# A graph and mixture-of-experts kernel: node rows normalised in two halves, chunk counts taken with the ones stationary, and the opening of the row steps rearranged

**Trace summary.** How to read it: one execution, slowest core, us unless ns; L and a number is a source line. 1 busy time by engine, 2 the same in 40 slices (tenths; PEclk the granted TensorE clock), 3 DMA queues, 4 the chain that set the end, 5 groups by cost and what they waited for, 6 DMA issues and landing times. The chain is left out here.

```text
span 1123.9 us, 22119 instructions
## 1 busy us (share of the span) xinstructions
PE 971.8 (86%) x8361; PEld 767.8 (68%) x8361; DVE 638.8 (57%) x1699; ACT 394.4 (35%) x704; POOL 250.6 (22%) x296
## 2 busy tenths in 40 slices
PE   4576899999999799999999999999993299999930
PEld 4444789888898688887888855555572177777720
DVE  7644678888885264462000003656677577777736
ACT  5254578887776011101000001323333033333310
POOL 2200000000000011110000002245455555656510
PEclk9988999999999899999999999989895699999975
DMA  8720355555534677774444624456524222222246
GB/s 289 247 92 1 137 217 212 211 215 214 213 149 178 235 257 271 271 272 166 150 148 152 244 98 153 156 189 203 184 68 149 78 70 81 87 83 82 78 158 212
DMA packets 95879, 187.47 MB, mean 167 GB/s; under 512 B 6930, under 2 KB 70930, under 8 KB 95514
## 3 DMA queue, kind: packets, MB, share of 16 engines
q1 hardware_dynamic: 73850, 125.37, 31.4%
q0 software_dynamic: 18272, 56.14, 14.5%
q10 hardware_dynamic: 3648, 4.47, 1.3%
HBM read 109.07 MB, written 76.88 MB: 165 GB/s over the span
## 5 line engine op out<-in xcount | busy, mean ns | idle before, releaser
L955 PE MATMUL ps<-region 128*128 128x257 f16 x1250 | 165.2, 273 | 0.0
L981 PE MATMUL ps<-ef,blocks 125*128 125x257 f16 x1250 | 140.7, 274 | 7.3 <-DMA blocks<-counts_dst_side 7.3
L1000 PE MATMUL ps<-blocks,ef 125*128 125x512 f16 (+2 forms) x700 | 142.5, 365 | 1.1 <-DVE ef L1368 1.1
L918 PE MATMUL ps<-region 128*128 128x256 f16 x1250 | 140.1, 274 | 2.0 <-issue 2.0
L981 PEld LDWEIGHTS ps<-ef,blocks 125*128 125x128 f16 x1250 | 122.5, 98 | 25.6 <-issue 7.6
L918 PEld LDWEIGHTS ps<-region 128*128 128x128 f16 x1250 | 122.8, 98 | 19.3 <-issue 2.2
L668 ACT ACTIVATE region<-ps 128x500 f16<-128x500 f32 (+1 forms) x175 | 95.6, 546 | 92.8 <-PE ps L889 91.4
L955 PEld LDWEIGHTS ps<-region 128*128 128x128 f16 x1250 | 115.1, 98 | 12.1
L1000 PEld LDWEIGHTS ps<-blocks,ef 125*128 125x128 f16 x700 | 69.6, 101 | 68.8 <-issue 4.3
L889 PE MATMUL ps<-blocks 128*128 128x125 f16 x1250 | 101.5, 220 | 14.9 <-DVE blocks L1223 12.5
L1223 DVE TENSOR_TENSOR blocks<-edge_cols,iota_h 128x1024 f16<-128x1024 f16 (+1 forms) x175 | 109.6, 626 | 0.0
(11 more groups left out here) (247 smaller groups left out, 1257.9 us busy)
## 6 DMA issues: line engine op xcount, KB each, us to landing
ounts_src_side_then_rows<-region SPq DMA_DIRECT2D x25, 800.0 KB, 3.3
counts_dst_side<-region SPq DMA_DIRECT2D x25, 800.0 KB, 3.3
region<-ounts_src_side_then_rows SPq DMA_DIRECT2D x25, 800.0 KB, 4.4
blocks<-counts_dst_side SPq DMA_DIRECT2D x10, 1664.0 KB, 9.2
stage<-L_ffn_W POOLq DMA_DIRECT2D x32, 512.0 KB, 4.8
blocks<-counts_dst_side SPq DMA_DIRECT2D x10, 1536.0 KB, 6.4
weights_split<-region POOLq DMA_DIRECT2D x16, 512.0 KB, 5.7
region<-weights_split POOLq DMA_DIRECT2D x16, 512.0 KB, 5.5
```

What stands on the lines that cost most here:

```text
L918: ins = e.matmul(ps[:, bank, 0:D], counts[:, a, :], feat[:, a, part * LOW:part * LOW + D], start=a == 0 and part == 0, stop=a == NT - 1 an ...
L955: ins = e.matmul(ps[:, 4 + s % 2, 0:n], counts[:, a, :], feat[:, a, at:at + n], start=a == 0 and at == 0, stop=a == NT - 1 and at == LOW, ...
L981: ins = e.matmul(ps[:, node_bank(b0 + k), 0:n], blocks[0:SROWS, h % 3, s - s0, k * P:(k + 1) * P], ef[0:SROWS, s, at:at + n], start=s == 0 ...
L1000: ins = e.matmul(ps[:, 2 * (n % 2) + fb, 0:w], ef[0:SROWS, s, part * LOW + fb * P:part * LOW + (fb + 1) * P], blocks[0:SROWS, h % 3, s - s ...
```

**Old kernel.**

| what | value |
|---|---|
| median of 3 runs | 1128.67 us (1127.19 to 1131.01) |
| the profiled execution: its time, its span | 1125.8 us, 1123.9 us |
| TensorE matmuls busy | 971.8 us, 86% |
| VectorE busy | 638.8 us, 57% |
| ScalarE busy | 394.4 us, 35% |
| GpSimd busy | 250.6 us, 22% |
| mean granted TensorE clock | 0.94 of full speed |

**Reference program.**

```python
def reference(x, src, dst, ...):                     # x: 3125 x 256, 103125 edges sorted by dst
    edge_index = jnp.stack([src, dst])
    x = x + gnn(layernorm(x), W1, b1, W2, b2, prelu_a, edge_index)
    x = x + ffn(layernorm(x)[None], gate_w, gate_b, W1, b1, W2, b2)[0]
    return x

def hypergraph_conv(x, hei, W, b, num_nodes, num_edges):   # twice in gnn, with a prelu between and behind
    src, he = hei[0], hei[1]
    xw = x @ W.T
    edge_feat = b_inv[:, None] * segment_sum(xw[src], he, num_segments=num_edges)
    out = d_inv[:, None] * segment_sum(edge_feat[he], src, num_segments=num_nodes)
    return out + b
...
# ffn: softmax gate over 8 experts, the best two of each row, gelu(x @ W1 + b1) @ W2 + b2 of each
```

**Modification.**

`x` is loaded by ScalarE's queue after the edges have landed instead of at the start, in two halves of 12 and 13 tiles with semaphores of their own, and statistics, deviations and norm factors are made for each half. In the chunk count the ones are the stationary operand and the comparisons move, so that a chunk takes two matmuls into one row of PSUM instead of five into columns; the row is copied to SBUF and turned by five one-column matmuls. The graph weights are turned after chunk 18 instead of after the last one. Seven row steps instead of two run before the first codes. In the first two strips ScalarE does its row steps ahead of the quad's copy, TensorE turns the codes behind its row steps, and VectorE takes the row steps of a quad, and copies the turned codes, after the one-hots of the next quad. The packing of the edge words moves behind the first codes, and a semaphore is merged with another.

```diff
...
-        EARLY = 2
+        EARLY = 7
         ROW_STEPS = [(EARLY + (NT + 2 - EARLY) * q // (2 * NQ), EARLY + (NT + 2 - EARLY) * (q + 1) // (2 * NQ)) for q in range(2 * NQ)]
+        X_HALVES = [(0, 12), (12, NT)]
...
-                e.dma_start(xt[r0:r1, NT - 1, :], x[(NT - 1) * P + r0:(NT - 1) * P + r1, :]).then_inc(s_x, 16)
+                e.dma_start(xt[r0:r1, NT - 1, :], x[(NT - 1) * P + r0:(NT - 1) * P + r1, :]).then_inc(s_x_rest, 16)
...
             e.dma_start(gw1[:, :, :], gW1.rearrange("(b p) f -> p b f", p=P)).then_inc(s_gw1, 16)
-            e.dma_start(xt[:, 0:NT - 1, :], x[0:(NT - 1) * P, :].rearrange("(a q) f -> q a f", q=P)).then_inc(s_x, 16)
             scalar_weight_norms(e)
+            e.wait_ge(s_dst, 48)
+            e.wait_ge(s_src, 48)
+            for (a0, a1), loaded in zip(X_HALVES, (s_x, s_x_rest)):
+                a1 = min(a1, NT - 1)
+                e.dma_start(xt[:, a0:a1, :], x[a0 * P:a1 * P, :].rearrange("(a q) f -> q a f", q=P)).then_inc(loaded, 16)
             e.wait_ge(s_cmax, 1)
...
-            e.wait_ge(s_var, 1)
-            e.activation(rstd[:, :], mv[:, :, 1], ACT.Sqrt, bias=epsc[:, 0:1]).then_inc(s_std, 1)
+            scalar_deviations(e, 0)
             for i in range(EARLY):
+                if i == EARLY - 1:
+                    scalar_deviations(e, 1)
                 scalar_row_step(e, i)
...
                     n = s * NQ + qi
+                    if s < 2:
+                        for i in range(*ROW_STEPS[n]):
+                            scalar_row_step(e, i)
                     e.wait_ge(s_onehot_used, n + 1)
                     if n == 0:
-                        e.wait_ge(s_pads, 4)
+                        e.wait_ge(s_pads, 5)
                     if s >= 2:
                         e.wait_ge(s_src_stored[s % 2], 16 * (s // 2))
                         e.wait_ge(s_p1, s - 1)
                     e.activation(side[:, s % 2, :, q0 * GROUP:(q0 + qn) * GROUP].rearrange("p a (g j) -> p a g j", j=GROUP),
                                  ps[:, QUAD_BANKS[n % 3], 0:qn * GC].rearrange("p (g a j) -> p a g j", a=NT, j=GROUP), ACT.Copy).then_inc(s_quad, 1)
-                    if s < 2:
-                        for i in range(*ROW_STEPS[n]):
-                            scalar_row_step(e, i)
...
+        def scalar_deviations(e, half):
+            a0, a1 = X_HALVES[half]
+            e.wait_ge(s_var, half + 1)
+            e.activation(rstd[:, a0:a1], mv[:, a0:a1, 1], ACT.Sqrt, bias=epsc[:, 0:1]).then_inc(s_std, 1)
...
+                    if a == X_HALVES[1][0]:
+                        e.wait_ge(s_norm, 2)
...
-                for t in range(NG // 125):
-                    ins = e.matmul(ps[0:125, 6, t:t + 1], below[0:EPARTS, c % CMP_RING, t * 125:(t + 1) * 125], (half_h if c in BY_ACT else ones_h)[0:EPARTS, :], start=c == 0 and t == 0,
-                                   stop=c == CH_ROW - 1 and t == NG // 125 - 1, skip_group_check=True)
+                for b, g0, g1 in ((6, 0, 512), (3, 512, NG)):
+                    ins = e.matmul(ps[0:1, b, 0:g1 - g0], (half_h if c in BY_ACT else ones_h)[0:EPARTS, :], below[0:EPARTS, c % CMP_RING, g0:g1],
+                                   start=c == 0, stop=c == CH_ROW - 1)
                 ins.then_inc(s_below_used, 1)
-            e.wait_ge(s_idents, 1)
-            tensor_graph_weights(e)
+                if c == 18:
+                    e.wait_ge(s_idents, 1)
+                    tensor_graph_weights(e)
+            e.wait_ge(s_start_row, 1)
+            for t in range(NG // 125):
+                ins = e.matmul(ps[0:125, 2, t:t + 1], start_row[:, t * 125:(t + 1) * 125], ones_f[0:1, 0:1], start=True, stop=True)
+            ins.then_inc(s_start_turned, 1)
             e.wait_ge(s_wturned_out, 4)
-            e.wait_ge(s_starts, 1)
             for i in range(EARLY):
...
                     ins.then_inc(s_onehot_used, 1)
-                    if n in CODES_AT:
-                        tensor_codes(e, CODES_AT[n])
                     if s < 2:
                         for i in range(*ROW_STEPS[n]):
                             tensor_row_step(e, i)
+                        if n in CODES_AT:
+                            tensor_codes(e, CODES_AT[n])
                     else:
                         tensor_strip_part(e, s - 1, qi)
...
             vector_graph_weights(e, v, settle)
-            e.wait_ge(s_x, 48)
-            for a in range(NT):
-                if a == 18:
-                    vector_starts(e, v, settle)
-                    vector_weights_out(e)
-                e.bn_stats(bn6[:, a, :], xt[:, a, :]).then_inc(vstep, v.one())
-            settle()
-            for a in range(NT):
-                ins = e.bn_aggr(mv[:, a, :], bn6[:, a, :])
-            ins.then_inc(s_var, 1)
-            e.wait_ge(s_std, 1)
-            e.reciprocal(rstd[:, :], rstd[:, :]).then_inc(vstep, v.one())
-            settle()
-            e.scalar_tensor_tensor(out=nmr[:, :], in0=mv[:, :, 0], scalar=-1.0, in1=rstd[:, :], op0=ALU.mult, op1=ALU.mult).then_inc(vstep, v.one())
-            e.tensor_scalar(rstd_s[:, :], rstd[:, :], FEATURE_SCALE, None, ALU.mult)
-            settle()
-            e.tensor_scalar(nmr_s[:, :], nmr[:, :], FEATURE_SCALE, None, ALU.mult).then_inc(s_norm, 1)
+            vector_statistics(e, 0, v, settle)
+            vector_weights_out(e)
+            vector_norm(e, 0, v, settle)
+            vector_starts(e, v, settle)
+            vector_statistics(e, 1, v, settle)
+            for i in range(4, EARLY - 1):
+                vector_row_step(e, i)
             vector_codes(e, 0, v, settle)
+            vector_row_step(e, EARLY - 1)
+            vector_norm(e, 1, v, settle)
+            vector_codes_out(e, 0)
+            e.scalar_tensor_tensor(out=word_f[0:EPARTS, :], in0=dst_i[0:EPARTS, :], scalar=float(1 << SRC_BITS),
+                                   in1=src_i[0:EPARTS, :], op0=ALU.mult, op1=ALU.add).then_inc(s_words, 1)
+            e.wait_ge(s_codes_out, 2)
...
+                    if n - 1 in CODES_AT:
+                        vector_codes_out(e, CODES_AT[n - 1])
                     if n in CODES_AT:
                         vector_codes(e, CODES_AT[n], v, settle)
-                    if s < 2:
-                        for i in range(*ROW_STEPS[n]):
+                    if 1 <= n <= 2 * NQ:
+                        for i in range(*ROW_STEPS[n - 1]):
                             vector_row_step(e, i)
...
-            e.tensor_scalar(start_r[0:125, :], ps[0:125, 6, 0:NG // 125], 0.5 * EPARTS * len(BY_ACT), None, ALU.add).then_inc(vstep, v.one())
+            e.tensor_copy(start_row[:, 0:512], ps[0:1, 6, :])
+            e.tensor_copy(start_row[:, 512:NG], ps[0:1, 3, 0:NG - 512]).then_inc(s_start_row, 1)
+            e.wait_ge(s_start_turned, 1)
+            e.tensor_scalar(start_r[0:125, :], ps[0:125, 2, 0:NG // 125], 0.5 * EPARTS * len(BY_ACT), None, ALU.add).then_inc(vstep, v.one())
...
-            e.scalar_tensor_tensor(out=word_f[0:EPARTS, :], in0=dst_i[0:EPARTS, :], scalar=float(1 << SRC_BITS),
-                                   in1=src_i[0:EPARTS, :], op0=ALU.mult, op1=ALU.add).then_inc(s_words, 1)
+
+        def vector_statistics(e, half, v, settle):
+            a0, a1 = X_HALVES[half]
+            e.wait_ge(*((s_x, 16) if half == 0 else (s_x_rest, 48)))
+            for a in range(a0, a1):
+                e.bn_stats(bn6[:, a, :], xt[:, a, :]).then_inc(vstep, v.one())
+                if half == 1 and a - a0 in (6, 10):
+                    vector_row_step(e, 2 + (a - a0 - 6) // 4)
+            settle()
+            for a in range(a0, a1):
+                ins = e.bn_aggr(mv[:, a, :], bn6[:, a, :])
+            ins.then_inc(s_var, 1)
+
+        def vector_norm(e, half, v, settle):
+            a0, a1 = X_HALVES[half]
+            e.wait_ge(s_std, half + 1)
+            e.reciprocal(rstd[:, a0:a1], rstd[:, a0:a1]).then_inc(vstep, v.one())
+            settle()
+            e.scalar_tensor_tensor(out=nmr[:, a0:a1], in0=mv[:, a0:a1, 0], scalar=-1.0, in1=rstd[:, a0:a1], op0=ALU.mult, op1=ALU.mult).then_inc(vstep, v.one())
+            e.tensor_scalar(rstd_s[:, a0:a1], rstd[:, a0:a1], FEATURE_SCALE, None, ALU.mult)
+            settle()
+            e.tensor_scalar(nmr_s[:, a0:a1], nmr[:, a0:a1], FEATURE_SCALE, None, ALU.mult).then_inc(s_norm, 1)
...
+        def vector_codes_out(e, t):
             for k, dstT in enumerate((placeT, codeT)):
                 e.wait_ge(s_codes_turned, 2 * (t + 1))
                 e.tensor_copy(dstT[:, t * 125:(t + 1) * 125, :].rearrange("p g r -> p r g"),
                               bank_h(2)[:, 2 * k * P:2 * (k + 1) * P].rearrange("p (r g) -> p r g", r=2)[:, :, 0:125]).then_inc(s_codes_out, 1)
-            if t == 0:
-                e.wait_ge(s_codes_out, 2)
...
```

(11 more changed lines are left out.)

**Estimate beforehand.** TensorE was taken as the limit once its pipeline runs, a loop of hand-overs as the opening's. The opening falls from 71 to 49 us, 22 less; a 2 us slip ahead leaves 20 us off: 1109 us, range 1102 to 1119.

**Outcome.** The edit saved 3.1% of the run time.

The kernel after takes 1093.95 us (median of 4 runs, 1093.57 to 1094.73) against 1128.79 us before (4 runs, 1127.19 to 1131.01): a ratio of 0.9691, 95% interval 0.9674 to 0.9708. The forecast was 1109 us with a range down to 1102 us, so the kernel is faster, as forecast, and by 15 us more than forecast. The two profiled executions stand at 1125.8 and 1094.05 us, spans 1123.9 and 1092.2 us, so 31.7 us of it can be followed in the traces; the other 3 us of the medians are no more than the kernel before differs from run to run (1125.7 to 1131.0 us over all groups of its runs).

A forecast was written before the change was run, and what follows sets the result against it.

The forecast's parts named there:

- the opening: First one-hot pair (43.33 us) to first turned strip (114.50 us): 71.2 us, limited by hand-overs, forecast to fall to 49 us.
- Nothing later gives it back: Behind the opening: the 20 us saved stays saved, since the later strips are bound by TensorE.
- the loop: Hand-overs in the opening: 6.0 us between quads, because VectorE makes next one-hots only after taking this quad's row steps.
- TensorE's own work: In the opening after the change: 14 quads, 20 row steps and 4 turns of codes, together 40.5 us.
- The allowance: In the opening: stalls and some slower spells, raising TensorE's 40.5 us of work to 49 us.
- The lead-in: Before the first one-hots: count and edges give 1 to 2 us, seven row steps and packing delay; net slip about 2 us.
- the 20 us of the forecast: Whole kernel: 22 us less in the opening, with the first one-hot pair about 2 us later.
- strongest way to the other side: In the opening: seven slow steps starve the codes by 8 us, row steps still stall each quad; 1134 us; slower 0.03.

**Why the prediction had the sign right and the size too small.**

The forecast was 1109 us in a range of 1102 to 1119 us; the kernel took 1093.95 us, against 1128.79 us before.

**Where the time goes: right.** The forecast put the whole effect into the opening, between VectorE's first one-hots and the first turned strip. The two marks moved from 43.33 and 114.50 us to 42.05 and 82.57 us, and the products behind them, up to 512 us, by 31.9 to 32.0 us. "Nothing later gives it back" held.

**The main cause of the gain: ScalarE's order, where the forecast named VectorE's.** The forecast said that 6.0 us pass from quad to quad "because VectorE makes the next one-hots only after it has taken this quad's row steps off PSUM". That was the wait that ended last in the timeline, not the one that held the loop. With VectorE's order alone put back in the kernel after, it took 1094.04 us against 1093.95 us, no difference that can be measured. With ScalarE's order alone put back it took 1106.72 us, 12.8 us more, and moving ScalarE's row steps ahead of the quad's copy in the kernel before, nothing else, took it to 1105.87 us, 21.5 us less, of some 34 in all. ScalarE's copy of a quad waits for matmuls that, when the wait begins, have not begun (in the run with ScalarE's order back the wait began at 69.7 us, the quad's matmuls at 70.65 us); the row step that stands behind it could have run, but ScalarE takes its instructions in order. The Trainium skill says so in "PSUM — Partial Sum Buffer", section "Engine vs sequencer instructions": the queues of ScalarE, VectorE and GpSimd are strict FIFO. The trace agrees: with ScalarE's order back it stood idle for 1.59 us ahead of the copy in the quad that was looked at, and TensorE then 1.21 us for the columns of the row step, 15.4 us over the 14 quads against 3.5 us. VectorE's wait for copied rows, 35.7 us before, was in the larger part the same delay, seen one engine further on: it fell to 14.8 us when only ScalarE's row steps were moved.

**The orders together** are 26.8 us of the gain on the kernel before (1101.43 us), and taking them out of the kernel after costs 23.1 us (1117.06 us). What VectorE's order and that of the codes add to ScalarE's is 4.4 us on the kernel before (1105.87 to 1101.43 us); on the kernel after, without ScalarE's, it is 10.3 us (1106.72 to 1117.06 us). So these two are not worth nothing: they cost little once ScalarE's order is the new one, and more while it is the old one, there as longer busy time of TensorE at a lower clock (44.35 against 32.99 us for the same work) and not as idle time. Which of the two carries it was not tried one by one, nor was VectorE's order alone on the kernel before.

**The step that failed most: the size of TensorE's own work.** The forecast put TensorE's work in the stretch at 40.5 us (20 row steps of 1.45 us, 14 quads of 0.65 us, four turns of codes of 0.6 us) and added 8.5 us for stalls and slower spells, 49 us in all. The allowance was about right: TensorE was idle for 8.3 us. The work was not: it was busy for 32.2 us, a slower spell of 6.8 us included, so the stretch took 40.5 us, and that this is the figure of the forecast's work term is chance. The sum added the durations of pieces that overlap. In the kernel after, row steps in a dense piece start 1.09 us apart (76.63 to 77.72 us) and a quad holds TensorE for 0.48 us; 20 x 1.09 and 12 full quads of 0.48 are 27.6 us, and with two short quads of 0.11 us and four turns of 0.22 us it is 28.7 us. The other 3.5 us of the 32.2 were not taken apart; some 2 us of them, by an estimate, are the lower clock level of 42.3 to 49.1 us. The term was 8.5 us too long (49 against 40.5 us).

**The lead-in: wrong in sign.** The forecast had the first one-hots slip by 2 us, since seven row steps and the packing stand before them; they came 1.3 us earlier, 3.3 us from the forecast. The packing and the second half's norm factors did cost about 1 us, but the seven steps cost nothing: TensorE turned the first codes at 39.62 us, as soon as VectorE had them, where in the kernel before they were ready at 39.7 us and stood behind the two early steps until 41.86 us. The seven ran while the gathers were under way: with half of the rows normalised, the factors were there at 26.2 us, not at 38.1 us, and TensorE took its first row step at 29.2 us. That they need early factors is shown by the kernel before with the new orders and seven early steps on an `x` normalised whole: its first one-hots came at 50.67 us, and it took 1101.04 us, no better than with two early steps (1101.43 us). What separates it from the kernel after, 7 us, is the rest of the change ahead of the stretch: the halves, the later load, the count and the places of the weights' turn and the packing, which were not taken apart. The faster count and the earlier edges, to which the forecast gave 1 to 2 us, did not bring the window starts forward at all: 29.79 us against 29.66 us, because VectorE took the counted row 3.3 us after it was complete, and turning it took TensorE 2.25 us.

**What is left.** The two terms, 8.5 and 3.3 us, make up 11.8 us of the 11.9 us between the 20 us of the forecast and the 31.9 us of the traces. The other 3 us, up to the 34.8 us between the medians, were not traced: the runs of the kernel before lie between 1125.7 and 1131.0 us over all groups, and its profiled execution, 1125.8 us, is near the lower end. The forecast's strongest way to the other side, 1134 us with the codes starved by 8 us and each quad stalled as before, did not occur, and its terms are not all given: 1128.67 and 8 would be 1136.7 us.

**What to carry to other kernels.**

When a chain of waits goes round between engines, the engine whose wait looks longest may only be showing another's delay; look for an engine that takes its instructions in order and stands before something not yet begun, with work behind it that could run, and move that work ahead of the wait. To size what is left once the waits are gone, take start-to-start times from a dense piece of the trace, not the sum of durations. And work brought forward pays only into time in which the engine waits anyway: seven early row steps were worth nothing behind late norm factors, and cost nothing beside the gathers.

**What the runs showed of the hardware.**

The slow orders showed in two parts, and the second was not expected. With all orders put back in the kernel after, TensorE was idle for as long as with ScalarE's alone put back (19.3 and 19.5 us), yet the stretch took 11.2 us more, at a mean granted clock of 0.79 against 0.97: it spent a part of the stretch at the lower of its two levels, 1.2 GHz. Windows of the kernel with all orders back, 46 to 56 us and 96 to 105 us, show both levels:

```profile
46.00:56.00 10.00, 8.59 (x38) 5.74 (x37) 4.76 (x12) 4.23 (x11) 0.00 (x0) 0.50 0.95 333
...
96.00:105.00 9.00, 5.62 (x30) 3.70 (x30) 3.66 (x10) 3.86 (x12) 0.00 (x0) 1.00 0.00 0
```

For the same pieces, a turn of two records took 0.63 us at 0.50 and 0.38 us at 1.00, a product of four 1.91 and 1.03 us, a quad 1.02 and 0.64 us. With all orders back, TensorE was granted 0.50 for 27.3 us of the stretch and was busy for 23.9 us of them; with ScalarE's alone back, for 3.4 us, busy for 2.8. If busy time shrinks at full clock by a factor of 1.7, as these durations do on average, the lower level cost 9.8 and 1.2 us: by this estimate it is some 8.6 of the 11.2 us. That the gaps pull the clock down was not isolated.

The clock column has to be checked against durations. It reads 1.00 where the trace holds no record of the clock, as in the kernel before until about 50 us. Two rows of that kernel, a turn of two records:

```profile
45.48 0.63 PE L831 MATMUL ps<-ident_f,ybuf 128*128 128x128 f32 x2
...
50.42 0.39 PE L831 MATMUL ps<-ident_f,ybuf 128*128 128x128 f32 x2
```

The first lasts as at 0.50, the second as at 1.00, though the column says 1.00 for both. So the kernel before spent the first 7 us of its stretch at the lower level too, and with four later spells of 3.4 us each it comes to about 21 of 71.2 us: its mean was about 0.85, not 0.90. The kernel before with ScalarE's row steps moved alone has the same long durations until about 50 us and none of the later spells. The kernel after was granted 0.50 from 42.3 to 49.1 us and 1.00 for the rest of its stretch.

Turning the counted row, five products of one row by 125 columns in float32, was recorded as ten pieces and took 2.25 us at a clock of 0.50 (26 to 30 us), as much as four whole chunks of the old count (0.54 us a chunk, 14.0 us for 26). The old count seems to have run at the lower level too, though the column says 1.00: the four matmuls that begin the turning of the graph weights took 1.20 us right behind it, against 0.71 us in the kernel after, whose new count was granted 1.00 from 15 to 23 us.
